# A graph network on one core: source rows drawn by matmul for 56 groups of edges instead of 64, in a loop of four steps with three draws

## The edit

The dense groups become 56, the windows 110, and the loop of a convolution has four steps of which the first three have a window; its windows' sums are weighed and added once a loop, 48 columns instead of 96. The convolution has 146 steps: 36 loops and two more steps with a window each. Windows alternate no longer strictly between two buffers: the third of a loop and the first of the next one both use buffer 0.

```diff
-DG = 64
+DG = 56
-WINDOWS = 126
+WINDOWS = 110
-UNROLL = 6
+SETS = 3
...
-    LOOPS = WINDOWS // UNROLL
-    TAIL = range(WINDOWS, STEPS)
+    LOOPS = STEPS // 4
+    TAIL = range(4 * LOOPS, STEPS)
+
+    def before(n, w):
+
+        return w if n == 0 else w - 2 if n == 1 else w - 1
...
-            def load(slot, u, dense):
-                if dense:
-                    sp.wait_ge(s["drawn"], u + 1)
+            def load(n, u, w):
+                slot = n % 2
+                if n < SETS:
+                    sp.wait_ge(s["drawn"], before(n, w) + 2)
...
+            def step(i, n, first, drawing=True):
+                u, w, slot, pair = 4 * i + n, SETS * i + n, n % 2, 2 * i + n // 2
+                if n < SETS:
+                    if n < SETS - 1 and drawing:
+                        draw(n + 1, w + 1, i)
+                    sum_d(slot, w)
+                else:
+                    draw(0, w, i + 1)
+                if n == 0 and not first:
+                    weigh_d(i - 1, pair - 1)
+                if n % 2 == 0 and not (first and n == 0):
+                    weigh(pair - 1, i - 1 if n == 0 else i)
+                sum_of_group(slot, u)
...
-                at = acc[:, bass.ds(n * (UNROLL * DW), UNROLL * DW)]
-                v.tensor_tensor(at, at, mem.ps[0:C, 3, 128:128 + UNROLL * DW], ALU.add).then_inc(s["added"], 1)
+                at = acc[:, bass.ds(n * (SETS * DW), sets * DW)]
+                v.tensor_tensor(at, at, mem.ps[0:C, 3, 128:128 + sets * DW], ALU.add).then_inc(s["added"], 1)
...
+            def step(i, n, first):
+                u, w, slot, pair = 4 * i + n, SETS * i + n, n % 2, 2 * i + n // 2
+                if n < SETS:
+                    hot_and_right_d(n, u, w)
+                    add_parts(slot, w)
+                    make_left_d(slot, w)
+                hot_and_right(slot, u)
+                make_left(slot, u, pair)
+                if n % 2 and not (first and n == 1):
+                    add(pair - 1, i - 1 if n == 1 else i)
+                if n == 1 and not first:
+                    add_d(i - 1, pair - 1)
```

More of the change, by code:

```diff
@@ L1744, in conv_window @@
     room = Room(mem.arena[:, ACC_END:])
-    sums_d = room(UNROLL * DW * KS * KS).rearrange("p (k n) -> p k n", k=KS * KS)
+    sums_d = room(SETS * DW * KS * KS).rearrange("p (k n) -> p k n", k=KS * KS)
     x = room(NB * C).rearrange("p (b c) -> p b c", c=C)
@@ L1793, in _ @@
                              weights[:, i2 * size:(i2 + 1) * size]).then_inc(s["weights_loaded"], 16)
-            def load(slot, u, dense):
-                if dense:
-                    sp.wait_ge(s["drawn"], u + 1)
+            def load(n, u, w):
+                slot = n % 2
+                if n < SETS:
+                    sp.wait_ge(s["drawn"], before(n, w) + 2)
                     sp.sem_inc(s["sp_passed"], 1)
                     sp.dma_start(hots[:, slot].rearrange("p d j e -> p (d j e)").bitcast(BF16),
-                                 mem.dense_hots[bass.ds(u, 1), :, :].rearrange("w p n -> p (w n)")
+                                 mem.dense_hots[bass.ds(w, 1), :, :].rearrange("w p n -> p (w n)")
                                  ).then_inc(s[f"hots{slot}"], 16)
@@ L1803, in load @@
                 sp.sem_inc(s["sp_passed"], 1)
-                if dense:
+                if n < SETS:
                     sp.dma_start(basis_d[:, slot, :],
                                  mem.dense[0:DROWS, :].rearrange("(p w t) f -> p w (t f)", p=P, w=WINDOWS)
-                                 [:, bass.ds(u, 1), :].rearrange("p w n -> p (w n)")).then_inc(s[f"dense{slot}"], 16)
+                                 [:, bass.ds(w, 1), :].rearrange("p w n -> p (w n)")).then_inc(s[f"dense{slot}"], 16)
                 sp.dma_start(basis[:, slot, :],
@@ L1810, in load @@
                              ).then_inc(s[f"basis{slot}"], 16)
[L1812 to L1816, removed]
+            with sp.Fori(0, LOOPS) as i:
+                for n in range(4):
+                    load(n, 4 * i + n, SETS * i + n)
+            for n, u in enumerate(TAIL):
+                load(n, u, SETS * LOOPS + n)
         @block.tensor
@@ L1828, in root_product, with draw @@
                 last.then_inc(s["root_done"], 1)
-            def draw(slot, u, k):
+            def draw(n, w, i):
+                slot = n % 2
+                k = i if n == 1 else 2 * i + n // 2
                 pe.wait_ge(s[f"hots{slot}"], 16 * k + 16)
-                pe.wait_ge(s["values_ready"], u + 1)
+                pe.wait_ge(s["values_ready"], w + 1)
                 pe.sem_inc(s["pe_passed"], 1)
@@ L1839, in draw, with sum_d @@
                 last.then_inc(s["drawn"], 1)
-            def sum_d(slot, u):
-                pe.wait_ge(s["used_d"], u + 3)
-                pe.wait_ge(s["kept_d"], u + 1)
+            def sum_d(slot, w):
+                pe.wait_ge(s["used_d"], w + 3)
+                pe.wait_ge(s["kept_d"], w + 1)
                 for t in range(SECTIONS):
@@ L1869, in weigh, with weigh_d @@
                 last.then_inc(s["weighed"], 1)
-            def weigh_d(n, pair):
-                pe.wait_ge(s["kept_d"], UNROLL * n + UNROLL + 1)
+            def weigh_d(n, pair, sets=SETS):
+                pe.wait_ge(s["kept_d"], SETS * n + sets + 1)
                 pe.wait_ge(s["added"], 2 * QUADS * pair + n + 1)
                 for k in range(KS * KS):
-                    last = nc.tensor.matmul(mem.ps[0:C, 3, 128:128 + UNROLL * DW], wt[:, k, :], sums_d[:, k, :],
+                    last = nc.tensor.matmul(mem.ps[0:C, 3, 128:128 + sets * DW], wt[:, k, :], sums_d[:, k, 0:sets * DW],
                                             start=(k == 0), stop=(k == KS * KS - 1))
@@ L1899, in _ @@
             draw(0, 0, 0)
[L1901 to L1923, removed]
+            def step(i, n, first, drawing=True):
[11 more added lines that the diff above has]
+                sum_of_group(slot, u)
+            for n in range(4):
+                step(0, n, True)
+            with pe.Fori(1, LOOPS) as i:
+                for n in range(4):
+                    step(i, n, False)
+            for n in range(len(TAIL)):
+                step(LOOPS, n, False, drawing=(n + 1 < len(TAIL)))
+            weigh_d(LOOPS, STEPS // 2 - 1, len(TAIL))
             weigh(STEPS // 2 - 1, LOOPS)
@@ L1927, in _, with show @@
         def _(act):
-            def show(slot, u, k, dense):
+            def show(n, u, k, w, i):
+                slot = n % 2
                 act.wait_ge(s[f"basis{slot}"], 16 * k + 16)
@@ L1932, in show @@
                 shown = nc.scalar.activation(mem.ps[:, 6 + slot, 0:at], basis[:, slot, :], ACT.Copy)
-                if dense:
-                    act.wait_ge(s[f"dense{slot}"], 16 * k + 16)
-                    act.wait_ge(s["used_d"], u + 1)
+                if n < SETS:
+                    act.wait_ge(s[f"dense{slot}"], 16 * (i if n == 1 else 2 * i + n // 2) + 16)
+                    act.wait_ge(s["used_d"], before(n, w) + 2)
                     nc.scalar.activation(rel_d[:, slot, :],
@@ L1951, in keep, with keep_d @@
                 kept.then_inc(s["kept"], 1)
-            def keep_d(n, u, i):
-                act.wait_ge(s["summed_d"], u + 3)
+            def keep_d(n, w, i):
+                act.wait_ge(s["summed_d"], w + 3)
                 act.wait_ge(s["weighed_d"], i + 1)
@@ L1964, in _ @@
                 nc.scalar.activation(mem.ps[:, 6 + slot, BANK - DW:], mem.iota_win[:, 0:DW], ACT.Copy)
-                show(slot, slot, 0, True)
+                show(slot, slot, 0, slot, 0)
             def root_copy(n):
@@ L1985, in _, with step @@
             root_take(len(batches) - 1)
[L1987 to L2000, removed]
+            def step(i, n, showing=True):
+                u, slot, pair = 4 * i + n, n % 2, 2 * i + n // 2
+                if n < SETS:
+                    keep_d(n, SETS * i + n, i)
+                if showing:
+                    later, m = (i, n + 2) if n < 2 else (i + 1, n - 2)
+                    show(m, u + 2, pair + 1, SETS * later + m, later)
+                keep(slot, u, pair)
+            with act.Fori(0, LOOPS) as i:
+                for n in range(4):
+                    step(i, n)
+            for n in range(len(TAIL)):
+                step(LOOPS, n, showing=False)
         @block.vector
@@ L2018, in hot_and_right, with hot_and_right_d @@
                                 ALU.mult)
-            def hot_and_right_d(slot, u):
-                dve.wait_ge(s["summed_d"], u + 1)
+            def hot_and_right_d(n, u, w):
+                slot = n % 2
+                dve.wait_ge(s["summed_d"], before(n, w) + 2)
                 dve.wait_ge(s["factors_ready"], u + 3)
+                dve.sem_inc(s["dve_passed"], 1)
                 at = factors_d(slot)
@@ L2025, in hot_and_right_d @@
                                 bcast(rel_d[:, slot, :], DW), iota(slot, DW).to_broadcast([P, SECTIONS, DW]), ALU.is_equal).then_inc(s["hot_d"], 1)
```

(26 more changed lines are left out.)

## The computation

```python
def _sconv(x, src, dst, basis, wi, W, R, b):
    n = x.shape[0]
    z = jnp.einsum('nc,kco->nko', x, W)
    msg = jnp.zeros((src.shape[0], W.shape[2]), x.dtype)
    for s in range(basis.shape[1]):
        msg = msg + basis[:, s, None] * z[src, wi[:, s]]
    agg = jax.ops.segment_sum(msg, dst, num_segments=n)
    cnt = jax.ops.segment_sum(jnp.ones((dst.shape[0],), x.dtype), dst, num_segments=n)
    agg = agg / jnp.clip(cnt, 1.0)[:, None]
    return agg + x @ R + b
```

## Baseline

| what | before |
|---|---|
| time of the profiled execution | 10440.99 us |
| its span | 10439.3 us |
| busy PE, DVE, POOL, ACT | 67%, 63%, 59%, 29% |
| first convolution, first to last L2015 (138 steps) | 4656.9 to 6144.4 us |
| one step with a window, DVE, no wait in it | 7.07 us |
| one step without a window, DVE, no wait in it (6043.02 to 6045.90) | 2.88 us |
| eight gathers of one group, POOL without a wait (5899.27 to 5909.25) | 9.98 us |
| granted PE clock, 4700 to 6160 us and 6050 to 6150 us | 0.96 and 0.78 |
| last L1064 (other one-hots) and last L938 (scatter) start | 2833.7 and 3012.1 us |

### Profiler output for the unedited kernel

The page is one execution under the profiler, slowest core; times in us unless marked ns, Lnnn a source line. Parts: engine busy times, 40 slices in busy tenths (PEclk is TensorE's granted clock), DMA queues, the critical chain, the costliest instruction groups (busy, mean ns, idle before and its releaser), DMA issues. The chain is left out here.

```text
span 10439.3 us, 282697 instructions
## 1 busy us (share of the span) xinstructions
PE 7016.3 (67%) x100436; PEld 6092.2 (58%) x100436; DVE 6574.0 (63%) x13114; ACT 3067.2 (29%) x6344; POOL 6125.3 (59%) x6504
## 2 busy tenths in 40 slices
PE   3554444435400489878888848888885888885877
PEld 1222222224400489868878848777775888874877
DVE  6665555558729767656666645666654666664666
ACT  1111111136615456532222212222221222221544
POOL 3777777766630255546666645666663666664544
PEclk8665665556555799979999978999996999997988
DMA  4000000024338767643333312333321333330665
GB/s 85 10 11 11 10 11 11 11 80 149 138 128 290 254 229 254 232 142 101 98 101 97 101 31 86 93 94 94 94 74 40 100 98 101 97 101 20 238 209 198
DMA packets 587680, 1127.85 MB, mean 108 GB/s; under 512 B 230280, under 2 KB 436409, under 8 KB 585402
## 3 DMA queue, kind: packets, MB, share of 16 engines
q1 hardware_dynamic: 404110, 1055.24, 30.0%
q0 software_dynamic: 174080, 63.69, 4.1%
q10 hardware_dynamic: 9216, 5.77, 0.3%
HBM read 891.44 MB, written 232.77 MB: 108 GB/s over the span
## 5 line engine op out<-in xcount | busy, mean ns | idle before, releaser
L1778 POOL DMA_INDIRECT arena<-node_table,index_slots x3312 | 3130.1, 945 | 1881.0 <-issue 1007.1
L605 POOL DMA_INDIRECT records_by_block<-arena x1616 | 1549.0, 959 | 634.4 <-issue 502.4
L1260 POOL TENSOR_TENSOR arena<-arena 128x416 f32<-128x416 f32 x980 | 926.5, 945 | 1421.8 <-ACT arena L1356 1421.2
L1319 PE MATMUL ps<-x_parts,arena 128*128 128x32 bf16 x36015 | 1054.1, 176 | 666.0 <-DVE x_parts L1406 634.6
L1319 PEld LDWEIGHTS ps<-x_parts,arena 128*128 128x128 fp8e4 x36015 | 989.7, 96 | 694.3 <-issue 689.6
L1837 PE MATMUL ps<-x_parts,nodes 128*128 128x96 bf16 x18522 | 974.3, 219 | 592.8 <-issue 348.3
L1837 PEld LDWEIGHTS ps<-x_parts,nodes 128*128 128x128 fp8e4 x18522 | 938.7, 106 | 639.5 <-issue 632.4
L1845 PE MATMUL ps<-arena 128*128 128x256 f32 x5292 | 1262.9, 391 | 0.0
L2065 DVE TENSOR_TENSOR arena<-arena,ps 32x12 f32 x1656 | 256.2, 155 | 1363.5 <-DVE arena L2065 1139.4
L1856 PE MATMUL ps<-arena 128*128 128x160 f32 x6624 | 1025.9, 309 | 123.1 <-DVE arena L2049 121.4
L1845 PEld LDWEIGHTS ps<-arena 128*128 128x128 f32 x5292 | 1002.7, 196 | 125.4
(11 more groups left out here) (289 smaller groups left out, 11525.7 us busy)
## 6 DMA issues: line engine op xcount, KB each, us to landing
nodes<-dense_onehots SPq DMA_DIRECT2D x378, 784.0 KB
arena<-onehot_of_dst SPq DMA_DIRECT2D x245, 800.0 KB, 6.2
arena<-onehot_of_src SPq DMA_DIRECT2D x245, 800.0 KB, 4.3
dense_onehots<-nodes SPq DMA_DIRECT2D x63, 1568.0 KB, 6.2
arena<-node_table,index_slots POOLq DMA_INDIRECT x3312
onehot_of_dst<-arena SPq DMA_DIRECT2D x49, 800.0 KB
onehot_of_src<-arena SPq DMA_DIRECT2D x49, 800.0 KB
arena<-basis_factors SPq DMA_DIRECT2D x414, 88.0 KB
```

What stands on the lines that cost most here:

```text
L605: nc.gpsimd.indirect_dma_start(mem.records, bass.IndirectOffsetOnAxis(q.place[:, slot, j:j + 1], 0), q.slot[:, slot, j, :], None).then_inc ...
L1260: nc.gpsimd.tensor_tensor(rest[:, ring, 0:n, :], msg[:, ring, 0:n, :], parts[:, ring, 0:n, 0:C], ALU.subtract).then_inc(s["rest_made"], 1)
L1319: last = nc.tensor.matmul(mem.ps[:, ring, n * C:(n + 1) * C], to_edge[:, slot, t, :], value, start=(part == 0), stop=(part == 2))
L1778: nc.gpsimd.indirect_dma_start(stage[:, slot, j, :], None, table, bass.IndirectOffsetOnAxis(mem.index[:, slot, j:j + 1], 0)).then_inc(s[f" ...
```

## On the chip

The edit cost 2.1% of the run time.

The changed kernel takes 10657.01 us (median of 4 runs, 10653.09 to 10659.04) beside 10438.41 us for the kernel before (4 runs on the same chip): ratio 1.0209, 95% interval 1.0191 to 1.0226. It is slower by 219 us. The profiled execution of it has a span of 10655.1 us, 216 us over the 10439.3 us of before.

What follows compares the result with a forecast made beforehand. GpSimd was taken to bound the scatter stage's end, VectorE the convolutions. Savings of 87 (scatters), 57 (stores), 3 (loads) and 50 us (convolutions, 105 less 55) made 197 us, to 10245 us; 10180 to 10320 us for 8 times in 10.

Steps and rivals of the forecast that it cites:

- The stages ahead of the convolutions: Scatter stage, storing stage and the loads before it: 87, 57 and 3 us less.
- Eight groups fewer in the scatter stage: End of the scatter stage, GpSimd alone, 10.83 us a group: ends 87 us earlier.
- Eight stored units fewer: Stage after the scatters, storing 63 units at 7.09 us each: 57 us less.
- The 3 us of shorter loads: Loads before the storing stage: some 3 us less.
- What bounds a convolution: Convolutions: VectorE is the bound; new loop near 40.8 us, just over GpSimd's 39.9 us for four groups.
- The pair of steps with two windows: New convolution loop, pair that also weighs the windows: stays at about 25 us.
- a cheaper weighing of the windows: Convolution loop, half the columns: 1.1 us less wait in each loop, 40 us over 36 loops.
- the other pair of steps: New convolution loop, pair losing one window: 4.2 us less, to about 17 us.
- a lower clock: TensorE in the convolutions, with fewer draws: 55 us struck off the 105 us gain.
- 36 loops of 40.8 us: Each convolution's loops of four steps: 35 us less in each of three convolutions, 105 us.
- the short end: End of each convolution: with 36 loops about 5 us over 1487 us, before the cheaper weighing of the windows.
- The strongest way to a slower kernel: Convolutions: TensorE granted 0.78, 3 us more a loop, 320 us, about 10490 us; slower by over 0.2% 0.03.

## Afterwards

### Why the prediction was wrong

The forecast was 10245 us, 197 us faster; 219 us slower was measured, 10657.01 us for 10438.41 us.

- **The stages ahead of the convolutions: right.** Eight groups fewer in the scatter stage were put at 87 us; from its first to its last scatter 88 us went (776.7 to 688.2 us). Eight stored units fewer were put at 57 us; 56 us went (439.4 to 383.1 us). The 3 us of shorter loads did not show. The convolutions started 152 us earlier.
- **What bounds a convolution: VectorE, but only where TensorE keeps up.** The pair of steps with two windows, forecast at 25 us less 1.1 us for a cheaper weighing of the windows, took 24.0 us in the mean. The number is right, the reason is not. The same pair took 24.3 us in the mean of the kernel before; the 25.0 us was that of a longer loop. The windows' weighing did fall from 2.83 to 1.55 us, but VectorE's wait behind it only from 2.1 to 1.9 us, since the draw ahead of it took 4.0 us for about 3. At the full clock, with TensorE kept busy, that wait was 0.0 us and the pair took 22.0 us.
- **The step that failed: the other pair of steps was said to lose one window, 4.2 us, and come to about 17 us, and 55 us in all were put down for a lower clock.** That pair took 21.9 us in the mean. The subtraction took VectorE's own work off, and left out that the additions at the pair's end also need TensorE's groups' weighing, which stands behind the windows' product, which waits for that step's left side. With two windows in the pair that chain was hidden (two of three pairs of the kernel before had no wait at all); with one, VectorE arrives 4 us earlier and waits 3.7 us. A loop took 45.9 us where 40.8 us were forecast, and 5.5 us of it were such waits. 5.0 us x 36 loops x 3 convolutions are 540 us, more than the whole distance of 412 us between forecast and result. VectorE's own work was judged rightly: with the weighing moved ahead of the product the pair took 17.3 us in most loops and 18.0 us in the mean. With the order kept and the clock full it took 19.6 us, 1.4 us of them waiting. So of the 3.7 us of wait 2.3 us came with the low clock, and the clock cost 440 us in all where 55 us were put down.
- **A slip in the sum.** 36 loops of 40.8 us are 1469 us, 18 us under 1487 us and not 35 us, even without the short end. That took some 50 us too many off the three convolutions.
- **The main cause of the measured outcome is TensorE's low clock, on a chain that the new order of steps leaves bare.** In the loop of four steps TensorE stands idle twice, 3.9 us ahead of the windows' product of the third step and 5.8 us ahead of the first step's draw, and each time starts again at the lower of its two levels: the same product took 4.7 to 6.3 us for 3.25 us, the same draw about 4 for 2.25 us, and the granted clock over 1000 us of the first convolution was 0.87 for 0.97. With 200 matmuls a loop added in those two places, whose results nobody reads, and nothing else changed, the clock over the same 1000 us was 1.00, the loop 41.6 us and the whole kernel 10216.97 us: 440 us faster than the changed kernel, and 2.1% faster than the one before. The kernel before was not run like that; its waits before additions are 207 us in the three convolutions and those of the changed kernel 585 us, and the 378 us between them are more than the 219 us lost.
- **The order on TensorE is a cure of its own, and needs no extra work.** With the groups' weighing of the third step alone moved ahead of the product it took 10255.47 us at a clock of 0.91, with all weighing moved to the start of its step 10103.15 us at 0.93. In that last run the weighings behind an idle stretch still ran slowly, 2.77 us for 1.55 and 4.01 us for 2.80 in the loop read, and no addition waited for them. So the loss needs both, a slow TensorE and the weighing behind the product, and mending either brings back most of it; with the order kept and the clock full, an estimated 150 us of wait are left (1.4 us x 36 x 3).
- **The strongest way to a slower kernel was named, and judged too unlikely.** The forecast had a TensorE that falls back in clock, 3 us more in each loop and 10490 us in all, and gave any slower kernel 3 chances in 100, while the likeliest case struck off 55 us for it. (10245 + 320 us, less the 55 us already struck off, are 10510 us and not 10490.) Its size was near; its reason was a clock of 0.78 as in steps without windows, where the idle stretches of the loop gave 0.87. The measured cost of the clock was 4.2 us a loop (45.8 to 41.6 us). The rows of before already had the idle stretch: in the kernel before TensorE stood idle 2.9 us ahead of a draw, which then took 3.8 us in some loops and 2.2 us in others, and in the second convolution 6.4 us, with a draw of 4.1 us.
- **One convolution is not three.** The sum was made from the first convolution, 1487 us. The second took 1582.0 us in the kernel before, 71.7 us a loop: VectorE stood 3.0 us ahead of one step of each loop for nothing that the profile shows, and behind TensorE's longer idle time (6.4 us) the next draw took 4.1 us and the next product 3.9 us for 3.25. The changed kernel doesn't have this, so it gained 95 us there that no term of the sum held; without it the kernel would be still slower against the one before. So it is partly luck that the kernel with the extra matmuls, at 10216.97 us, comes near the forecast: its first convolution takes 1501 us, 14 us more than before, where 35 us less were forecast. With only the two counts changed and the old loop kept, that second convolution ran at 66.6 us a loop, its convolution took 84 us less than expected, and the kernel took 10435.18 us, the same as before (ratio 0.9985). Why the 3.0 us stood in that one convolution was not settled.

The Trainium skill says on the page "TensorE: Matmul & The Clock Gate", section "Part 1: The HAM clock gate (the "warmup" mystery)", that the array's clock is passed whole or halved by how busy TensorE has been of late, and in "HAM oscillation — how this bites in real kernels" that a loop whose waits let it cool starts every pass cold. The trace agrees: over the product behind 3.9 us without a matmul 0.52 or 0.70 was granted, over the work behind it 1.00, and none of the 105 such products of the three convolutions ran at its full speed.

### What to carry to other kernels

When work is taken off the engine that bounds a stretch, ask what was hidden behind it: follow the chain to the next wait on every other engine and put its length beside the time that is left. Price an engine's operations by what it did just before: here the same product took 3.25 us behind other work and 4.7 to 6.3 us behind 3.9 us of waiting, so a lighter load made the same matmuls slower. In an engine's ordered list, put work whose inputs are long ready ahead of the instruction that waits; it shortens the chain, and here it raised the clock a little too (0.87 to 0.91 and 0.93). When a slow kernel has idle stretches on TensorE, matmuls that nobody reads, put into them, tell what the clock costs.

### What the runs showed of the hardware that was not expected

- The cost of an idle stretch is not a fixed one. After the same 3.90 us without a matmul the same 14 matmuls took 4.66 us in one loop and 6.25 us in the next, and the loops of the changed kernel took about 44.6, 45.1 or 47.0 us from third step to third step. What differs is how long the lower clock lasted: 0.70 was granted over the product of 4.66 us and 0.52 over the one of 6.25 us. What sets that moment no run here shows.
- A half-filled idle stretch gives less than its share. 104 unread matmuls a loop took 4.7 us, left 3.1 and 2.2 us idle and won 165 us; 200 left 0.7 and 0.5 us and won 440 us. Behind the same 2.2 us of idle time the product took 3.3 us in 41 loops and 4.8 to 5.0 us in 64.
- A slower TensorE can be free. With all weighing ahead of draw and product, the windows' and the groups' weighing took 6.5 us together (5679.99 to 5686.50) where the changed kernel took 4.1 us (5694.14 to 5698.25). The granted clock over them and the next draw was 0.64, and no addition waited for them.
